# Layer 0's eight experts of 176 channels laid side by side as eleven full chunks

## The chip, the cores and the metric

The kernel runs on one core of one Trainium2 chip. The metric is the device time of one execution in microseconds, the median of several runs. A core has a matrix engine (TensorE, rows PE for matmuls and PEld for weight loads), a vector engine (VectorE, DVE), an activation engine (ScalarE, ACT), GpSimd (POOL) and SyncE (SP), whose queue issues the DMAs.

## What is computed

Four transformer layers on x of shape (2, 512, 256), 1024 tokens of width 256, each layer an attention (or scan) part and a feed-forward part, all in float32. The change touches one part, layer 0's mixture of experts:

```python
logits = flat @ gate_w.T                      # flat: 1024 x 256, 8 experts
probs = softmax(logits); routing_weights, selected = top_k(probs, 2)
gu = einsum('th,eoh->teo', flat, gate_up_proj)   # 176 gate and 176 up channels per expert
gate, up = split(gu, 2)
act = silu(gate) * up                         # t x e x 176
expert_out = einsum('tei,ehi->teh', act, down_proj)
out = einsum('te,teh->th', cw, expert_out)    # cw: 0 for experts not selected
```

Every expert is computed for every token, and the combine weights cw (mostly zero) scale the hidden rows. Layer 2 has a mixture of the same form with 640 channels and ten experts.

## The kernel before

The program is a list of eight parts, one after another, with a barrier between them. Part two is `layer0_experts` (L923), which calls `mixture` (L553 to L873) with eight experts of 176 channels. Layer 2's part calls the same `mixture` with ten experts of 640 channels.

`mixture` keeps hidden channels on the 128 partitions and 512 tokens (a half) on the free axis. An expert's channels are cut into chunks of at most 128 (L550): for 176 channels one of 128 and one of 48. A unit is one chunk and one half of the tokens, so an expert has four units and layer 0 has 32. Per unit:

1. TensorE, gate and up (L723): 12 matmuls of 512 columns. Each product is made of three passes over split operands, `PASSES = [(0, 0), (0, 1), (1, 0)]`, a high part (fp32r) and a low remainder, over two input chunks, once for gate and once for up.
2. ScalarE, `silu` of the gate bank (L782). VectorE multiplies with the up bank into `product` (L838) and, in the same step, with the combine weights into `hidden` (L843).
3. ScalarE copies hidden to its high part (L790), VectorE subtracts to get the low part (L850).
4. TensorE, down (L736): 12 matmuls of 256 columns, four token tiles by three passes, adding up in the four banks `Y` over the whole stage. The four banks are set to zero by a matmul of zeros ahead (L710).

The down product of unit k is issued behind the gate-up group of unit k+2. Beside its own work every step splits one piece of the weights of the chunk two ahead: a ScalarE copy (L639, `high_weights`) and a VectorE subtraction (L644, `low_weights`), one of the two pieces (gate-up, down) per step.

Ahead of the units stand the layer norm and the transposes of x (`Front`), the split of x (L766, L809) and the router: 32 small matmuls (L705), then a chain on VectorE that ends in `combine`. The combine weights are turned by TensorE (L748), copied by ScalarE (L774), stored to DRAM by a DMA (L681) and read back broadcast over 128 partitions (L671), one expert at a time, two buffers. The order on TensorE at the start is written out:

```python
            def step(i, k, seen):
                gate_up(i, k, seen)
                if seen == 0:

                    pe.wait_ge(combine_ready, 1)
                    for t in range(NT):
                        last = pe.transpose(c.bank[2 + t // 4][0:E, (t % 4) * P:(t % 4 + 1) * P],
                                            combine[:, t, :], c.ident[:, :])
                    last.then_inc(combine_turned, 1)
                    pe.wait_ge(combineT_ready, 2)
                if seen >= 2:
                    down(*unit(i, k, 2))
```

The first turn of two experts (eight units) and the last are written out, the two turns between are a loop on each engine (`Fori`). Behind the last unit VectorE adds Y to x in four pieces (L866) and takes the statistics for the next layer norm (L101). SyncE loads two experts' weights at the start of the part and each further expert when its buffer's last piece is split.

Of the kernel before, what the change touches and what calls it, by code (L numbers as in the profile page):

```python
# [19 lines left out]
F32 = mybir.dt.float32  # L20
BF16 = mybir.dt.bfloat16
F16 = mybir.dt.float16
F32R = mybir.dt.float32r
I32 = mybir.dt.int32
ALU = mybir.AluOpType
ACT = mybir.ActivationFunctionType
AX = mybir.AxisListType

P = 128
BATCH, SEQ, D = 2, 512, 256  # L30
TOK = BATCH * SEQ
NT = TOK // P
DC = D // P
# [8 lines left out]
def linker(eng, semaphore):  # L42


    count = [0]

    def link(step):
        count[0] += 1
        step.then_inc(semaphore, 1)
        eng.wait_ge(semaphore, count[0])  # L50

    return link
# [45 lines left out]
def tile_stats(dve, c, t, added, count):  # L98

    dve.wait_ge(added, count)  # L100
    dve.bn_stats(c.stats[:, t, :], c.x[:, t, :])  # L101
# [439 lines left out]
PASSES = [(0, 0), (0, 1), (1, 0)]  # L541
# [375 lines left out]
L0_EXPERTS = Experts(8, 8, 176, 4)  # L917
# [2 lines left out]
MIX_WORDS = 4608  # L920


def layer0_experts(nc, c):  # L923
    mixture(nc, c, "l0f", L0_EXPERTS, c.l0_gate, c.l0_gate_loaded, c.dram["l0_gu"],
            c.dram["l0_down"], c.combine_dram[0:8], SoftmaxRouting())


def layer2_experts(nc, c):
# [761 lines left out]
def channel_tiles(w):  # L1690


    import numpy as np
    out = np.zeros((P, NCH1) + w.shape[1:], w.dtype)
    at = 0
    for m, rows in enumerate(CH_TILES):
        out[:rows, m] = w[at:at + rows]
        at += rows
    return out


def more_layouts(a, o):
    w = a["L1_attn_W_in"]
    o["l1_wz"] = rows_to_partitions(w[:, :INNER])
    o["l1_wx"] = rows_to_partitions(w[:, INNER:2 * INNER + 2 * STATE])
    o["l1_wdt"] = rows_to_partitions(w[:, 2 * INNER + 2 * STATE:])
    o["l1_wout"] = rows_to_partitions(a["L1_attn_W_out"])
    o["l1_norm_w"] = a["L1_attn_norm_w"].reshape(INNER // P, P).T
    o["l1_conv_w"] = channel_tiles(a["L1_attn_conv_w"])
    o["l1_conv_b"] = channel_tiles(a["L1_attn_conv_b"])  # L1710
    o["l1_dt_bias"], o["l1_A_log"], o["l1_D"] = a["L1_attn_dt_bias"], a["L1_attn_A_log"], a["L1_attn_D"]
    o["l1_up"] = rows_to_partitions(a["L1_ffn_up_w"])
    o["l1_down"] = rows_to_partitions(a["L1_ffn_down_w"])
    o["l1_we"] = rows_to_partitions(a["L1_ffn_expert_weight"])
    o["l1_gate"] = rows_to_partitions(a["L1_ffn_gate_w"])
    o["l1_gamma"], o["l1_beta"] = a["L1_ffn_ln_gamma"], a["L1_ffn_ln_beta"]
    o["l3_fc"] = rows_to_partitions(a["L3_ffn_w_fc"].T)
    o["l3_proj"] = rows_to_partitions(a["L3_ffn_w_proj"].T)
    o["l2_wq"] = rows_to_partitions(a["L2_attn_w_q"].T)
    o["l2_q2l"] = a["L2_attn_q_to_latent"].reshape(NH * HD, LATENT).T  # L1720
    o["l2_wk"] = rows_to_partitions(a["L2_attn_w_k_down"].T)
    o["l2_wv"] = rows_to_partitions(a["L2_attn_w_v_down"].T)
    o["l2_vup"] = a["L2_attn_v_up"].transpose(1, 0, 2).reshape(LATENT, D)
    o["l2_wout"] = rows_to_partitions(a["L2_attn_w_out"].T)
    o["l3_wq"] = rows_to_partitions(a["L3_attn_Wq"].reshape(D, -1))
    o["l3_wk"] = rows_to_partitions(a["L3_attn_Wk"].reshape(D, -1))
    o["l3_wv"] = rows_to_partitions(a["L3_attn_Wv"].reshape(D, -1))
    o["l3_wo"] = rows_to_partitions(a["L3_attn_Wo"])
# [623 lines left out]


PARTS = [layer0_attention, layer0_experts, layer1_scan, layer1_mlp, layer2_attention, layer2_experts, layer3_attention, layer3_mlp]


# [43 lines left out]
def rows_to_partitions(w):  # L2400

    return w.reshape(-1, P, w.shape[-1]).transpose(1, 0, 2)
# [8 lines left out]
def layouts(a):  # L2411
    import numpy as np
    o = {"x": a["L0_attn_x"]}
    o["l0_wq"] = rows_to_partitions(a["L0_attn_Wq"])
    o["l0_wk"] = rows_to_partitions(a["L0_attn_Wk"])
    o["l0_wv"] = rows_to_partitions(a["L0_attn_Wv"])
    o["l0_wo"] = rows_to_partitions(a["L0_attn_Wo"])
    o["l0_bo"] = a["L0_attn_bo"]
    o["l0_gate"] = rows_to_partitions(a["L0_ffn_gate_w"].T)
    o["l0_gu"] = gate_up_layout(a["L0_ffn_gate_up_proj"])  # L2420
    o["l0_down"] = a["L0_ffn_down_proj"].transpose(0, 2, 1)
    o["l2_router"] = rows_to_partitions(a["L2_ffn_w_router"].T)
    g = np.concatenate([a["L2_ffn_wg"], a["L2_ffn_sg"]])
    u = np.concatenate([a["L2_ffn_wu"], a["L2_ffn_su"]])
    o["l2_gu"] = gate_up_layout(np.concatenate([g, u], axis=1))
    o["l2_down"] = np.concatenate([a["L2_ffn_wd"], a["L2_ffn_sd"]]).transpose(0, 2, 1)
    more_layouts(a, o)
    return o
# [18 lines left out]
```

## Time and profile before

| what | value |
| --- | --- |
| time, median of 3 runs | 1814.58 us (1812.71 to 1815.88) |
| profiled execution, first to last instruction | 1817.4 us |
| TensorE matmuls, busy | 1530.0 us, 84% |
| VectorE busy | 1030.9 us, 57% |
| ScalarE busy | 770.6 us, 42% |
| layer 0's mixture, first DMA to last statistics | 229.4 to 394.0 us |
| DMA | 72.6 MB, mean 40 GB/s |

The profiled execution has no time of its own beside its span, which is 2.8 us over the median of the runs. Engines work side by side, so busy time is no time lost by itself; what sets the end of a stage is read from waits and from the order in time. Matmuls overlap, so that the "busy" time of a group is a little longer than the distance from its start to the start of the next one. The granted clock is the share of TensorE's full 2.4 GHz.

### The profile page before, as it was taken

The page shows a single profiled execution, that of the slowest core. Times are in us where ns is not written, and L with a number is a line of the kernel's source. Part 1 is how long each engine was busy: PE and PEld are TensorE (multiplying, and loading weights), DVE is VectorE, ACT ScalarE, POOL GpSimd, SP SyncE. Part 2 cuts the span into 40 slices and gives each one's busy share as a digit, 9 for nine tenths or more (in the row PEclk, how much of TensorE's full clock was granted, in tenths as well). Part 3 has the DMA queues.
Part 4 walks back from the last instruction along what each step waited for, and adds up shares of the span by engine and source line. Part 5 has one row for each costly group of instructions (what it writes and reads, how often), then busy time and mean ns, then how long its engine had stood idle before and what let it go on. Part 6 is the DMA issues. An engine that isn't in the chain of part 4 may idle for free. (4 is left out here: it accounts for less than half of the span.)

```text
span 1817.4 us, 27427 instructions
## 1 busy us (share of the span) xinstructions
PE 1530.0 (84%) x9332; PEld 1198.5 (66%) x9332; DVE 1030.9 (57%) x2283; ACT 770.6 (42%) x1782; POOL 182.1 (10%) x566
## 2 busy tenths in 40 slices
PE   5577779989876857767799999999969999999967
PEld 3454457763545724445578888888857888878756
DVE  5678655557575658898456666666653333323334
ACT  3677533325313336676244333433334333333323
POOL 0000000000253000000000000000003333333110
PEclk9899889979796876797699999999988999999998
DMA  7211021100000012110221111111020000000000
GB/s 237 83 56 51 20 84 48 59 1 1 1 1 1 0 49 80 46 46 35 87 73 63 56 56 55 55 55 55 1 116 1 1 1 1 0 0 1 1 1 24
DMA packets 32453, 72.61 MB, mean 40 GB/s; under 512 B 3555, under 2 KB 14179, under 8 KB 30581
## 3 DMA queue, kind: packets, MB, share of 16 engines
q1 hardware_dynamic: 32372, 71.57, 11.2%
q8 instruction: 47, 0.77, 0.2%
q14 instruction: 34, 0.27, 0.0%
HBM read 64.15 MB, written 7.41 MB: 39 GB/s over the span
## 5 line engine op out<-in xcount | busy, mean ns | idle before, releaser
L723 PE MATMUL bank<-layer_experts_x_parts,yer_experts_weight_parts 128*128 128x512 f32 (+1 forms) x1584 | 388.7, 395 | 2.4 <-ACT layer_experts_work L774 2.4
L723 PEld LDWEIGHTS bank<-layer_experts_x_parts,yer_experts_weight_parts 128*128 128x128 f32 (+1 forms) x1584 | 278.9, 182 | 72.2 <-ACT layer_experts_work L774 3.0
L736 PEld LDWEIGHTS bank<-yer_experts_weight_parts,yer_experts_hidden_parts 128*128 128x128 f32 (+1 forms) x1584 | 205.7, 190 | 21.8 <-DVE yer_experts_hidden_parts L850 6.9
L736 PE MATMUL bank<-yer_experts_weight_parts,yer_experts_hidden_parts 128*128 128x256 f32 (+1 forms) x1584 | 212.3, 283 | 5.6 <-DVE yer_experts_hidden_parts L850 5.6
L357 PE MATMUL bank<-ident,layer_attention_work 128*128 128x128 f32 x640 | 147.0, 336 | 82.4 <-DVE layer_attention_work L476 52.9
L838 DVE TENSOR_TENSOR layer_experts_work<-bank,layer_experts_work 128x512 f32<-128x512 f32 (+1 forms) x132 | 91.1, 690 | 184.2 <-ACT layer_experts_work L782 184.2
L357 PEld LDWEIGHTS bank<-ident,layer_attention_work 128*128 128x128 f32 x640 | 81.5, 162 | 147.6 <-ACT layer_attention_work L420 71.6
L782 ACT ACTIVATE layer_experts_work<-bank 128x512 f32<-128x512 f32 (+1 forms) x132 | 78.7, 596 | 185.5 <-PE bank L723 185.5
L430 ACT ACTIVATE layer_attention_work<-bank 128x128 f16<-128x128 f32 (+3 forms) x256 | 112.0, 437 | 94.4 <-PE bank L367 93.5
L790 ACT ACTIVATE yer_experts_hidden_parts<-layer_experts_work 128x512 fp32r<-128x512 f32 (+1 forms) x132 | 83.5, 633 | 155.1 <-DVE layer_experts_work L843 155.1
L470 DVE TENSOR_REDUCE layer_attention_work<-bank 128x1 f32<-128x128 f32 (+3 forms) x256 | 125.0, 488 | 41.4 <-PE bank L350 36.2
L1906 PEld LDWEIGHTS bank<-layer_attention_kv,layer_attention_probs 128*128 128x128 f32 x1024 | 133.1, 191 | 16.0 <-issue 5.2
L1955 ACT ACTIVATE layer_attention_probs<-bank 128x512 f32<-128x512 f32 x128 | 76.4, 597 | 158.5 <-PE bank L1895 156.0
L420 ACT ACTIVATE layer_attention_work<-bank,layer_attention_work 128x128 f32<-128x128 f32 (+3 forms) x256 | 134.4, 525 | 18.7 <-DVE layer_attention_work L470 18.2
L1906 PE MATMUL bank<-layer_attention_kv,layer_attention_probs 128*128 128x129 f32 x1024 | 135.6, 275 | 1.9 <-DVE layer_attention_o_tok L2012 1.6
L1895 PE MATMUL bank<-layer_attention_qT,layer_attention_kT 128*128 128x512 f32 x384 | 129.5, 445 | 1.4 <-DVE layer_attention_kT L1998 1.4
L476 DVE TENSOR_TENSOR layer_attention_work<-bank,layer_attention_work 128x128 f16<-128x128 f32 (+3 forms) x256 | 123.2, 481 | 5.8 <-ACT layer_attention_work L430 3.8
L347 PE MATMUL bank<-layer_attention_big 128*128 128x128 bf16 (+3 forms) x256 | 87.7, 344 | 37.2 <-DMA layer_attention_big<-qk_parts 37.0
L850 DVE TENSOR_TENSOR yer_experts_hidden_parts<-layer_experts_work,yer_experts_hidden_parts 128x512 fp32r<-128x512 f32 (+1 forms) x132 | 91.3, 692 | 36.8 <-ACT yer_experts_hidden_parts L790 31.5
L843 DVE TENSOR_TENSOR layer_experts_work<-layer_experts_work,layer_experts_combine_b 128x512 f32<-128x512 f32 (+1 forms) x132 | 91.3, 692 | 12.2 <-DMA layer_experts_combine_b<-combine_weights 6.6
L367 PEld LDWEIGHTS bank<-layer_attention_qkv,layer_attention_work 128*128 128x128 f16 x1280 | 83.0, 109 | 8.7 <-DVE layer_attention_work L476 2.1
L367 PE MATMUL bank<-layer_attention_qkv,layer_attention_work 128*128 (+1 forms) x1280 | 81.9, 194 | 1.6 <-DVE layer_attention_work L476 1.6
(289 smaller groups left out, 2246.1 us busy)
## 6 DMA issues: line engine op xcount, KB each, us to landing
layer_experts_ring<-in_l_gu SPq DMA_DIRECT2D x10, 1280.0 KB, 5.8
layer_attention_big<-qk_parts SPq DMA_DIRECT2D x128, 96.0 KB
layer_experts_combine_b<-combine_weights SPq DMA_DIRECT2D x18, 512.0 KB, 3.8
layer_experts_ring<-in_l_down SPq DMA_DIRECT2D x10, 640.0 KB, 7.1
qk_parts<-layer_attention_big SPq DMA_DIRECT2D x8, 768.0 KB, 6.3
layer_attention_big<-qk_parts SPq DMA_DIRECT2D x64, 64.0 KB
layer_experts_ring<-in_l_gu SPq DMA_DIRECT2D x8, 352.0 KB, 4.2
layer_attention_wq<-in_l_wq SPq DMA_DIRECT2D x1, 2048.0 KB, 9.8
```

Of the source, the lines that this page charges most:

```text
L357: last = pe.transpose(T_BANKS[k % 2][:, m * P:(m + 1) * P], probs[:, k % 2, m * P:(m + 1) * P], c.ident)
L367: last = pe.matmul(C_BANKS[k // QTOK][:, at:at + PARTS3 * HD], p[:, k % 2, m * P:(m + 1) * P], v_parts[:, b * SEQT + m, bass.ds(h, 1), :, ...
L420: act.activation(probs[:, k % 2, 0:n], S_BANKS[k % 4][:, 0:n], ACT.Exp, bias=negmax[:, k % 4:k % 4 + 1], accum_out=rowsum[:, k // QTOK, b ...
L430: act.activation(hi[:, k % 2, 0:n], T_BANKS[k % 2][:, 0:n], ACT.Copy)\
L470: dve.tensor_reduce(negmax[:, at], S, AX.X, ALU.max, negate=True)\
L476: dve.tensor_tensor(lo[:, k % 2, 0:n], T_BANKS[k % 2][:, 0:n], hi[:, k % 2, 0:n], ALU.subtract).then_inc(s["lo_ready"], 1)
L723: last = pe.matmul(c.bank[2 * (k % 2) + m][0:rows, :], split_weights(ch, 0, a)[:, kk, m, :], x_parts[:, b, kk, half * 512:(half + 1) * 512 ...
L736: last = pe.matmul(Y[t // 2][:, (t % 2) * D:(t % 2 + 1) * D], hidden_parts[0:rows, a, k % 2, q * P:(q + 1) * P], split_weights(k // 2, 1, ...
L843: dve.tensor_tensor(hidden[0:rows, k % 2, :], product[0:rows, k % 2, :], combine_b[0:rows, s, half * 512:(half + 1) * 512], ALU.mult).then ...
L850: dve.tensor_tensor(hidden_parts[0:rows, 1, k % 2, :], hidden[0:rows, k % 2, :], as_f32(hidden_parts[0:rows, 0, k % 2, :]), ALU.subtract)\
L1895: last = pe.matmul(bank[3 + v % 2][:, :], kT[:, b, x, m * P:(m + 1) * P], qT[:, b, y, j, :], start=(p == 0), stop=(p == len(PASSES) - 1))
L1906: last = pe.matmul(O[i // 2][:, i % 2, :], probs[:, v % 4, i * P:(i + 1) * P], kv[:, b, m, L3D:2 * L3D + 1], start=(m == 0 and i % 2 == 0) ...
```

## The change

`layer0_experts` gets a body of its own in place of the call of `mixture`. The 8 x 176 = 1408 hidden channels are laid side by side and cut into eleven chunks of exactly 128, which cross the borders of experts; `more_layouts` lays the arrays out so on the host. A unit is again one chunk and one half: 22 units. Since a chunk can hold rows of two experts, the combine weights are broadcast per run of rows (`pieces`), into three buffers. The differences in the order of work:

- all weights are loaded at the start, by eight DMAs in four groups; none is loaded later, and nothing is a loop
- `product` has four buffers, and hidden is made two steps behind its product; the down product of unit k stands behind the gate-up group of unit k+3
- both pieces of a chunk's weights are split in one step, in every second step
- no matmuls of zeros: the first down product of each bank starts it
- the transposes of the combine weights go to two of the banks Y and stand behind the second gate-up group, and TensorE does not wait for their copies there

```diff
+L0_INTER = 176
+L0_CHUNKS = 8 * L0_INTER // P
+L0_LOADS = [slice(0, 1), slice(1, 3), slice(3, 7), slice(7, L0_CHUNKS)]
+
 def layer0_experts(nc, c):
-    mixture(nc, c, "l0f", L0_EXPERTS, c.l0_gate, c.l0_gate_loaded, c.dram["l0_gu"],
-            c.dram["l0_down"], c.combine_dram[0:8], SoftmaxRouting())
...
+    NCH, E, SLOTS, LAG = L0_CHUNKS, 8, 5, 3
...
+    product = [m.rearrange("p k n -> p (k n)") for m in (c.l0_wq, c.l0_wk, c.l0_wv, c.l0_wo)]
+    hidden = c.part_sb("hidden", [P, 2, 512])
+    combine_b = c.part_sb("combine_b", [P, 3, TOK])
...
+    def pieces(n):
+        row, end = n * P, (n + 1) * P
+        while row < end:
+            e = row // L0_INTER
+            stop = min(end, (e + 1) * L0_INTER)
+            yield e, row - n * P, stop - row
+            row = stop
...
+    def chunk_at(k):
+        ch = k // 2 + 2
+        return ch if k % 2 == 0 and ch < NCH else None
...
+        def _(sp):
+            for i, group in enumerate(L0_LOADS):
+                sp.dma_start(raw_gu[:, group, :], c.dram["l0_gu"][group].rearrange("a p n -> p a n"))\
+                    .then_inc(wts_loaded[i], 16)
+                sp.dma_start(raw_down[:, group, :], c.dram["l0_down"][group].rearrange("a p n -> p a n"))\
+                    .then_inc(wts_loaded[i], 16)
+            sp.wait_ge(s["combineT_ready"], 2)
+            sp.dma_start(c.combine_dram[0:E], combineT[0:E, :]).then_inc(s["combine_stored"], 16)
+            sp.wait_ge(s["combine_stored"], 16)
+            for n in range(NCH):
+                if n >= 3:
+                    sp.wait_ge(s["hidden_ready"], 2 * (n - 3) + 2)
+                for e, row, rows in pieces(n):
+                    sp.dma_start(combine_b[row:row + rows, n % 3, :],
+                                 c.combine_dram[e].unsqueeze(0).to_broadcast([rows, TOK]))\
+                        .then_inc(combine_loaded[n], 16)
...
+        def _(pe):
...
+            for k in range(NU + LAG):
+                if k < NU:
+                    if k == 1:
+                        pe.wait_ge(s["exp_wanted"], 1)
+                    gate_up(k)
+                if k == 1:
+                    pe.wait_ge(s["combine_ready"], 1)
+                    for t in range(NT):
+                        last = pe.transpose(Y[2 + t // 4][0:E, (t % 4) * P:(t % 4 + 1) * P],
+                                            combine[:, t, :], c.ident)
+                    last.then_inc(s["combine_turned"], 1)
+                if k >= LAG:
+                    if k == LAG + 1:
+                        pe.wait_ge(s["combineT_ready"], 2)
+                    down(k - LAG)
...
+        def _(act):
...
+            for k in range(NU + 2):
+                if k < NU:
+                    act.wait_ge(s["gate_up_done"], k + 1)
+                    if k >= 2:
+                        act.wait_ge(s["product_ready"], k - 1)
+                    act.activation(silu[:, k % 2, :], bank[2 * (k % 2)][:, :], ACT.Silu)\
+                        .then_inc(s["silu_done"], 1)
+                    if k == 1:
+                        combine_rows()
+                    if chunk_at(k) is not None:
+                        high_weights(act, chunk_at(k))
+                if k >= 2:
+                    high_hidden(k - 2)
...
+        def _(dve):
...
+            for k in range(NU + 2):
+                if k < NU:
+                    product_of(k)
+                    if chunk_at(k) is not None:
+                        low_weights(dve, chunk_at(k))
+                if k >= 2:
+                    hidden_of(k - 2)
+                    low_hidden(k - 2)
...
 def more_layouts(a, o):
+    gu = a["L0_ffn_gate_up_proj"].reshape(8, 2, L0_INTER, D).transpose(1, 0, 2, 3)
+    gu = gu.reshape(2, L0_CHUNKS, P, DC, P).transpose(1, 4, 3, 0, 2)
+    o["l0_gu"] = gu.reshape(L0_CHUNKS, P, DC * 2 * P)
+    o["l0_down"] = a["L0_ffn_down_proj"].transpose(0, 2, 1).reshape(L0_CHUNKS, P, D)
```

`high_hidden(k)` waits for the down product of unit k-2, whose buffer it takes; `high_weights` of a chunk from the sixth on waits for the down products of the chunk five back; gate-up group k waits for the product of unit k-2.

## Rows read from the trace of the kernel before

**Rows 1.** Waits, 262 to 384 us: who waited for whom, us in total, times, longest.

```profile
PEld bank L736 <- issue: 4.9, 14, 0.4
```

**Rows 2.** Windows, TensorE: stretch, length, busy (matmuls), granted clock, DMA share, GB/s.

```profile
229.50:233.00 3.50, 0.00 (x0) 0.52 0.71 174
240.00:246.60 6.60, 6.60 (x23) 0.50 0.00 0
256.00:258.40 2.40, 0.00 (x0) 1.00 0.84 325
258.40:300.00 41.60, 41.57 (x232) 1.00 0.17 52
437.50:440.50 3.00, 0.00 (x0) 1.00 0.00 0
441.50:444.50 3.00, 3.00 (x5) 0.50 0.00 0
```

**Rows 3.** Order in time, TensorE, layer 0, one expert: start, us, what.

```profile
264.16 2.91 PE L723 MATMUL bank<-layer_experts_x_parts,yer_experts_weight_parts 128*128 128x512 f32 x12
...
281.65 0.64 PE L723 MATMUL bank<-layer_experts_x_parts,yer_experts_weight_parts 128*128 128x512 f32 x2
```

**Rows 4.** Order in time, layer 2's mixture, one unit, all engines.

```profile
1009.86 2.91 PE L723 MATMUL bank<-layer_experts_x_parts,yer_experts_weight_parts 128*128 128x512 f32 x12
...
1012.61 1.59 PE L736 MATMUL bank<-yer_experts_weight_parts,yer_experts_hidden_parts 128*128 128x256 f32 x12
1012.80 0.60 ACT L782 ACTIVATE layer_experts_work<-bank 128x512 f32<-128x512 f32 x1 [1.47 <-PE bank L723]
1013.30 0.63 ACT L639 ACTIVATE yer_experts_weight_parts<-layer_experts_ring 128x512 fp32r<-128x512 f32 x1
1013.43 0.69 DVE L838 TENSOR_TENSOR layer_experts_work<-bank,layer_experts_work 128x512 f32<-128x512 f32 x1 [1.37 <-ACT layer_experts_work L782]
...
1014.04 2.91 PE L723 MATMUL bank<-layer_experts_x_parts,yer_experts_weight_parts 128*128 128x512 f32 x12
1014.16 0.69 DVE L843 TENSOR_TENSOR layer_experts_work<-layer_experts_work,layer_experts_combine_b 128x512 f32<-128x512 f32 x1
1014.77 0.69 DVE L644 TENSOR_TENSOR yer_experts_weight_parts<-layer_experts_ring,yer_experts_weight_parts 128x512 fp32r<-128x512 f32 x1
1014.89 0.63 ACT L790 ACTIVATE yer_experts_hidden_parts<-layer_experts_work 128x512 fp32r<-128x512 f32 x1 [0.96 <-DVE layer_experts_work L843]
1015.55 0.69 DVE L850 TENSOR_TENSOR yer_experts_hidden_parts<-layer_experts_work,yer_experts_hidden_parts 128x512 fp32r<-128x512 f32 x1
```

**Rows 5.** Order in time, the start of layer 0's mixture.

```profile
242.20 1.87 PE L710 MATMUL bank<-zerob 128*128 128x512 bf16 x4
...
243.51 4.61 PE L723 MATMUL bank<-layer_experts_x_parts,yer_experts_weight_parts 128*128 128x512 f32 x12
...
247.96 1.04 PE L748 MATMUL bank<-ident,layer_experts_work 128*8 128x128 f32 x8
...
250.18 1.28 ACT L782 ACT_TABLE_LOAD   x1
...
256.29 0.69 DVE L843 TENSOR_TENSOR layer_experts_work<-layer_experts_work,layer_experts_combine_b 128x512 f32<-128x512 f32 x1 [3.50 <-DMA layer_experts_combine_b<-combine_weights]
...
258.43 1.70 PE L736 MATMUL bank<-yer_experts_weight_parts,yer_experts_hidden_parts 128*128 128x256 f32 x12 [2.44 <-DVE yer_experts_hidden_parts L850]
```

**Rows 6.** Order in time, the end of layer 0's mixture.

```profile
385.13 3.22 PE L736 MATMUL bank<-yer_experts_weight_parts,yer_experts_hidden_parts 128*128 128x256 f32 x24
...
388.05 0.68 DVE L850 TENSOR_TENSOR yer_experts_hidden_parts<-layer_experts_work,yer_experts_hidden_parts 48x512 fp32r<-48x512 f32 x1 [0.70 <-ACT yer_experts_hidden_parts L790]
...
388.79 1.90 PE L736 MATMUL bank<-yer_experts_weight_parts,yer_experts_hidden_parts 48*128 48x256 f32 x12 [0.44 <-DVE yer_experts_hidden_parts L850]
...
390.73 0.69 DVE L866 TENSOR_TENSOR x<-x,bank 128x512 f32<-128x512 f32 x1
```

**Rows 7.** Windows, the load of layer 2's first experts: busy by engine, clock, DMA share, GB/s.

```profile
891.00:903.00 12.00, 8.72 (x39) 7.88 (x40) 8.53 (x25) 6.12 (x12) 0.00 (x0) 0.54 0.83 316
```

155 lines of the change are left out of this document (added).

## The prediction

> **What bounds the kernel now.** The whole kernel runs eight parts one after another behind barriers, and the change touches only layer 0's mixture of experts, so the whole-kernel shares say little; I read that stretch alone. First the waits between 262 and 384 us, the steady part of this stage: those of ScalarE and VectorE cost nothing, so the reader is to look for TensorE's, and the only one is its own "issue" gap, for no engine [rows 1]. Then the busy time of TensorE in windows: 41.57 of 41.60 us at a granted clock of 1.00 [rows 2]. So from about 258 us on TensorE sets the pace, and what counts is how many units it runs and how long one takes. Then the order in time: four units of layer 0 (one expert: two halves of a full chunk, two of a 48-row chunk) take 281.65 - 264.16 = 17.49 us, 4.37 us each [rows 3]. Layer 2 runs the same code with full chunks only, and a unit there takes 1014.04 - 1009.86 = 4.18 us, 2.75 of it gate and up (to 1012.61), 1.43 down [rows 4]. A 48-row unit is thus no cheaper than a full one. Last the two ends, where TensorE is not the bound: the start, where the first down product waits for the combine weights [rows 5], and the end, where the chain of the last unit runs alone [rows 6].
>
> **The body.** Before: 8 experts x 2 chunks x 2 halves = 32 units. After: 11 chunks x 2 halves = 22. I count from the first down product. Before, it starts at 258.43 with three gate-up groups done [rows 5]; call T the start of the down group that follows the last gate-up group: 385.13 [rows 6], so the 29 remaining gate-up groups took 126.70 us. After, four gate-up groups lie ahead of the first down product (LAG is 3), 18 remain, 18 x 4.18 = 75.24 us. The body gives -51.46 us. I take 4.18 without doubt in its size: same engine operations, same shapes, same layout of weights in the buffer, rows 4.
>
> **The start.** The four matmuls of zeros go. The first gate-up group then starts where they did, 242.20 instead of 243.51, 1.31 earlier. It waits for the same two pieces as before, the first ones split, and I take them as not late 1.31 us sooner (if they are, the gain here is lost, and the gate group ends where it did). The granted clock is 0.50 (1.2 of 2.4 GHz) until at least 246.6 [rows 2], I take 246.8. Before, the group ran 3.29 us at half clock and 1.16 at full until the transposes, 2.8 us of work at full clock; started at 242.20 it has done 4.6/2 = 2.3 by 246.8 and ends at 247.3. But the transposes of the combine weights now stand behind a second gate-up group: 247.3 + 2.75 = 250.05 instead of 247.96 [rows 5]. +2.10 us on the path transposes, two copies, store, broadcast, hidden, its high and low part, first down product, which took 258.43 - 247.96 = 10.47 us (256.29 for hidden) and does so again: the first broadcast covers one expert's 128 rows as before. ScalarE must be free when the transposes end (1.04 later, 251.1): it has behind the first group a table load of 1.28 us, Silu 0.60, one chunk's two copies 0.97 and Silu again, 247.3 + 3.5 = 250.8, in time. So the first down product starts at 260.53. Bounds: if the clock is full from the outset the first group is 2.3 us shorter, -0.2 us; if the five broadcasts now queued together (1.57 MB for 1.05) land as one, 0.52 MB at 0.31 MB per us [rows 7] more, 1.7 us, +3.8 us.
>
> **The clock.** The third and fourth gate-up groups run 251.1 to 256.8, and then TensorE idles to 260.53: 3.7 us, where it idled 2.44 before [rows 5]. At 2.4 us idle the clock stayed 1.00 (256.0 to 258.4). After an idle stretch of 3.0 us from 437.5 on it was found at 0.50 for 3 us with matmuls running, and in the idle stretch from 229.5 to 233.0 it was at 0.52 before work came back [rows 2]. 3.7 us is nearer to these, so I take one such stretch, the 3.0 us with its edges 3.4, at half clock: a loss of 1.7 us. Ends: 0, and half of the 6.6 us stretch at 240, 3.3 us. The Trainium skill, "TensorE: Matmul & The Clock Gate", Part 1, says that the array drops to half its clock after idling and returns after sustained work, which speaks against a change that lengthens an idle stretch; by it the term is 1.7, by the nearest row on the other side (the 2.4 us idle) it is 0. The trace agrees with the rule at 437.5.
>
> **The waits inside the body.** Hidden of unit k-2 is now made in step k, behind unit k's product, and in even steps behind both splits of a chunk's weights; its down product comes one group of TensorE later. From rows 4, with T the start of a down group: Silu at T+0.19, product T+0.82, the next independent VectorE operation 0.61 after a 512-wide one and 0.35 after a 256-wide one. Split of gate-up T+1.43 (ScalarE's copy is done at T+1.32), split of down T+2.04, hidden T+2.39; its high part 0.73 later, its low part 0.66 after that, T+3.78, and TensorE 0.74 behind the start of the low part (388.05 to 388.79) [rows 6]: T+4.52. TensorE wants it at T+4.18. The wait is 0.34 us, and a down group that starts out of a wait takes 1.70 instead of 1.59 [rows 4, 5], 0.45 together. Before, nothing waited here: hidden was made in its own step ahead of the splits. Odd steps have no splits: low part out at T+3.6, in time. Chunks 4 to 10 are split in steps k = 4 to 16: 7 waits, +3.15 us, +0.11 for the first group out of its wait. Ends: 0 if the operations overlap better than here; 7 x 0.81 = 5.7 if none overlaps (each step 0.04 after the end of the last).
>
> **The end.** Before: T = 385.13, last down product 388.79 = T+3.66, third addition into x at 390.73 = T+5.60 [rows 6]. After, at T of unit 21, hidden of 19, 20 and 21 are all unmade. VectorE: product T+0.82, hidden 19 T+1.43, high 2.16, low 2.82, down T+3.56; hidden 20 T+3.43, high 4.16, low 4.82; hidden 21 T+5.43, high 6.16 (its buffer is free once down 19 is through at T+5.25), low 6.82, last down product T+7.56, third addition 1.94 later as before, T+9.50. +3.90 us. Nothing covers it: TensorE has only four short groups there. Ends: 3 and 4.5.
>
> **What costs nothing.** Loads: eight DMAs on SyncE's queue from the stage's start at 229.4, 4.3 MB, moved by about 245 at the rate of 316 GB/s that layer 2's load shows [rows 7], before the combine weights need the queue at 252; chunk 0 is first and smaller than before. Cover gone: see the slow rival. Then 18 broadcasts instead of 8, 5.8 MB instead of 4.2: three buffers deep, each asked for when the chunk three back is through, so about 17 us ahead of its use, against 6 us from store to use at the start [rows 5]. GpSimd's memset goes; nobody waited for it. Four product buffers: the product of unit k waits for hidden k-4, long done. More semaphores to clear at the barrier: nothing seen for either number of them.
>
> **Sum.** -51.46 + 2.10 + 1.70 + 3.15 + 0.11 + 3.90 = -40.50. The profiled span is 1817.4 us, the median of the three runs 1814.58, so the profile is 0.16% long and the terms can stand unscaled: 1814.6 - 40.5 = 1774.1 us. What lies behind the stage starts earlier by as much; where the clock's falls then lie in layers 1 and 2 is open, and I give that the spread of the runs before, +-3 us (no change could be told within 0.2%, 3.6 us).
>
> **Rivals.** (A) *The buffers hide it*: no waits in the body and no fall of the clock: +3.15 and +1.70 go, 1769.2. For it: the sum is made of offsets of 0.3 us, and the clock stayed up once. Against it: rows 2 at 437.5. 22%. (B) *Issue gaps*: TensorE's queue gaps of 0.35 us (14 in 4.9 us) [rows 1] appear at down groups of 48 rows; if they come from the written-out code and not the shape, 44 groups x 0.35 = +15.4, 1789.5. Against it: the loop's instructions show them like the others, layer 2 has none. 6%. (C) *The ends cost more*: broadcasts land as one, two stretches at half clock, waits of 0.81: +1.7 +1.6 +2.5, 1779.9. 18%. (D) *Slower than before*: the weights' loads, now all queued ahead of the store of the combine weights on SyncE's queue, hold it. They have 22.7 us before it starts to matter (229.4 to 252.1); it decides once 4.3 MB take 22.7 + 40.5 = 63 us, under 69 GB/s, and at 60 GB/s (72 us) the time is 1774.1 + 49 = 1823. Against it: 316 GB/s in rows 7. 3%. (E) The change is not what it says (units not 22): the loops run to NU = 22, 1%. My forecast: 50%.
>
> **How the numbers follow.** 1774.1 is the likeliest case, own range 1771 to 1777. For 8 in 10: below it reaches A less 1.5 of the later layers' play, 1767.5; above it reaches C, 1780.5. B, D, E and the far edges stay out. Slower holds D and half of E; within 0.2% next to nothing; all else is faster by some 2.2%.
>
> **What would show it.** TensorE with 264 + 264 matmuls in the stage; units of 4.18 us in steps 17 to 21 and pairs of 8.8 us up to 16, with VectorE's low part of hidden named as releaser seven times; first down product near 260.5 behind an idle of 3.7 us and a granted clock of 0.50 for 3.4 us after it; last down product 7.6 us behind the last gate-up group; the stage's last addition near 350. I am wrong if a broadcast ends TensorE's wait in the body, if units are 4.37 or more with "issue" behind them, or if a later layer is longer by more than 3 us.

## The result: 2.4% faster, and the profile after

The changed kernel takes 1773.53 us (median of 4 runs, 1770.85 to 1775.34) against 1815.23 us (1812.71 to 1824.80) of the kernel before, a ratio of 0.9761 with a 95% interval of 0.9732 to 0.9789. That is 41.7 us less; the forecast was 40.5 us less, 1774.1.

The profiled execution of the changed kernel spans 1771.4 us (its own time is 1773.1, 1.7 over the span), that of before 1817.4, 46.0 us less. I measure the stage from the issue of its first weight DMA to the third addition of Y into x: before from 229.37 to 390.73, 161.36 us; after from 227.36 to 347.84, 120.48 us. So the stage gave 40.88 us, against 40.50 forecast. The other 5.1 us lie outside it, 2.0 in the attention ahead, which no edit touches. Over all profiles of this study the part of the span outside the stage runs from 1644 to 1656 us, and the profiled execution of before has the longest of it. So the stage's length is what the experiments are read by.

Times on the page of after are 2.01 us early against before's, since the stage starts at 227.36. First its start, in order of time (start, us, what), answering to [rows 5]:

```profile
240.12 8.00 PE L1042 MATMUL bank<-layer_experts_x_parts,layer_experts_wt_parts 128*128 128x512 f32 x24
...
241.44 1.28 ACT L1106 ACT_TABLE_LOAD   x1
...
247.96 1.03 PE L1068 MATMUL bank<-ident,layer_experts_work 128*8 128x128 f32 x8
...
250.13 0.33 SPq L1014 DMA_DIRECT2D combine_weights<-layer_experts_work  x1
...
256.67 0.69 DVE L1152 TENSOR_TENSOR layer_experts_hidden<-l_wq,layer_experts_combine_b 128x512 f32<-128x512 f32 x1 [2.62 <-DMA layer_experts_combine_b<-combine_weights]
...
258.81 2.93 PE L1053 MATMUL bank<-layer_experts_wt_parts,yer_experts_hidden_parts 128*128 128x256 f32 x12 [4.32 <-DVE yer_experts_hidden_parts L1158]
...
261.53 3.21 PE L1042 MATMUL bank<-layer_experts_x_parts,layer_experts_wt_parts 128*128 128x512 f32 x12
...
264.58 1.59 PE L1053 MATMUL bank<-layer_experts_wt_parts,yer_experts_hidden_parts 128*128 128x256 f32 x12
```

Moved by 2.01, the first gate-up group starts at 242.13 (forecast 242.20), the transposes at 249.97 (250.05), the first down product at 260.82 (260.53). It is preceded by 4.32 us of idling, and it takes 2.93 us, not 1.70: the clock. TensorE's windows (stretch, length, busy, granted clock, DMA share, GB/s), answering to [rows 2]:

```profile
245.50:254.50 9.00, 8.98 (x44) 1.00 0.20 53
254.50:258.40 3.90, 0.00 (x0) 1.00 0.90 220
258.80:261.80 3.00, 2.99 (x13) 0.50 0.48 156
262.50:300.00 37.50, 36.87 (x205) 1.00 0.18 57
```

Behind 3.9 idle microseconds stand 3.0 us of matmuls at a granted clock of 0.50, 1.2 of 2.4 GHz. Then the waits between 262 and 338 us (who waited for whom, us, times, longest), answering to [rows 1]: no "issue" row is left, and TensorE now does wait for VectorE, seven times.

```profile
PEld bank L1053 <- DVE yer_experts_hidden_parts L1158: 4.1, 7, 0.6
...
PE bank L1053 <- DVE yer_experts_hidden_parts L1158: 1.1, 7, 0.2
```

In order of time, two units out of the middle, an odd and an even step, answering to [rows 3, 4]. The group behind the wait starts 3.07 us after its gate-up group, the free one 2.75 after its own:

```profile
274.78 2.91 PE L1042 MATMUL bank<-layer_experts_x_parts,layer_experts_wt_parts 128*128 128x512 f32 x12
277.85 1.69 PE L1053 MATMUL bank<-layer_experts_wt_parts,yer_experts_hidden_parts 128*128 128x256 f32 x12 [0.16 <-DVE yer_experts_hidden_parts L1158]
279.38 2.91 PE L1042 MATMUL bank<-layer_experts_x_parts,layer_experts_wt_parts 128*128 128x512 f32 x12
282.13 1.60 PE L1053 MATMUL bank<-layer_experts_wt_parts,yer_experts_hidden_parts 128*128 128x256 f32 x12
```

And VectorE's side of one such wait, where T is 282.13: hidden at T+2.37, its high part T+3.09, its low part T+3.75, down product T+4.50, against 2.39, 3.12, 3.78 and 4.52 forecast.

```profile
284.50 0.69 DVE L1152 TENSOR_TENSOR layer_experts_hidden<-l_wv,layer_experts_combine_b 128x512 f32<-128x512 f32 x1
285.22 0.63 ACT L1098 ACTIVATE yer_experts_hidden_parts<-layer_experts_hidden 128x512 fp32r<-128x512 f32 x1 [1.47 <-DVE layer_experts_hidden L1152]
285.88 0.69 DVE L1158 TENSOR_TENSOR yer_experts_hidden_parts<-layer_experts_hidden,yer_experts_hidden_parts 128x512 fp32r<-128x512 f32 x1 [0.70 <-ACT yer_experts_hidden_parts L1098]
...
286.63 1.69 PE L1053 MATMUL bank<-layer_experts_wt_parts,yer_experts_hidden_parts 128*128 128x256 f32 x12 [0.16 <-DVE yer_experts_hidden_parts L1158]
```

Last the end, answering to [rows 6]: three down products out of waits, the last 7.55 us behind T = 338.56 (7.56 forecast).

```profile
338.56 1.59 PE L1053 MATMUL bank<-layer_experts_wt_parts,yer_experts_hidden_parts 128*128 128x256 f32 x12
342.12 1.69 PE L1053 MATMUL bank<-layer_experts_wt_parts,yer_experts_hidden_parts 128*128 128x256 f32 x12 [1.97 <-DVE yer_experts_hidden_parts L1158]
344.11 1.69 PE L1053 MATMUL bank<-layer_experts_wt_parts,yer_experts_hidden_parts 128*128 128x256 f32 x12 [0.30 <-DVE yer_experts_hidden_parts L1158]
346.11 1.70 PE L1053 MATMUL bank<-layer_experts_wt_parts,yer_experts_hidden_parts 128*128 128x256 f32 x12 [0.30 <-DVE yer_experts_hidden_parts L1158]
```

### The profile page after: what moved, and what is told of

Read it like the earlier page. It is cut to its first block and busy times, and to the rows that moved or that the text cites. A ratio compares the mean times of both kernels' runs of the same rounds, so it can differ in the third digit from the quotient of the medians.

```text
span 1771.4 us, 26745 instructions
## 1 busy us (share of the span) xinstructions
PE 1474.3 (83%) x9088; PEld 1167.7 (66%) x9088; DVE 1005.6 (57%) x2243; ACT 756.5 (43%) x1752; POOL 182.4 (10%) x565
## 5 line engine op out<-in xcount | busy, mean ns | idle before, releaser
L723 PE MATMUL bank<-layer_experts_x_parts,yer_experts_weight_parts 128*128 128x512 f32 x1200 | 292.4, 393 | 1.2 <-ACT layer_experts_work L774 1.2
L723 PEld LDWEIGHTS bank<-layer_experts_x_parts,yer_experts_weight_parts 128*128 128x128 f32 x1200 | 220.1, 189 | 43.6 <-ACT layer_experts_work L774 1.5
L736 PEld LDWEIGHTS bank<-yer_experts_weight_parts,yer_experts_hidden_parts 128*128 128x128 f32 x1200 | 156.9, 191 | 10.9 <-DVE yer_experts_hidden_parts L850 3.4
L736 PE MATMUL bank<-yer_experts_weight_parts,yer_experts_hidden_parts 128*128 128x256 f32 x1200 | 159.6, 283 | 2.8 <-DVE yer_experts_hidden_parts L850 2.8
L838 DVE TENSOR_TENSOR layer_experts_work<-bank,layer_experts_work 128x512 f32<-128x512 f32 x100 | 69.1, 691 | 135.4 <-ACT layer_experts_work L782 135.4
L782 ACT ACTIVATE layer_experts_work<-bank 128x512 f32<-128x512 f32 x100 | 59.7, 597 | 139.6 <-PE bank L723 139.6
L790 ACT ACTIVATE yer_experts_hidden_parts<-layer_experts_work 128x512 fp32r<-128x512 f32 x100 | 63.3, 633 | 113.2 <-DVE layer_experts_work L843 113.2
L850 DVE TENSOR_TENSOR yer_experts_hidden_parts<-layer_experts_work,yer_experts_hidden_parts 128x512 fp32r<-128x512 f32 x100 | 69.3, 693 | 25.1 <-ACT yer_experts_hidden_parts L790 20.5
L2153 PEld LDWEIGHTS bank<-layer_attention_qT,layer_attention_kT 128*128 128x128 f32 x384 | 65.9, 191 | 19.2 <-issue 10.5
```

The source lines that it names most:

```text
L723: last = pe.matmul(c.bank[2 * (k % 2) + m][0:rows, :], split_weights(ch, 0, a)[:, kk, m, :], x_parts[:, b, kk, half * 512:(half + 1) * 512 ...
L736: last = pe.matmul(Y[t // 2][:, (t % 2) * D:(t % 2 + 1) * D], hidden_parts[0:rows, a, k % 2, q * P:(q + 1) * P], split_weights(k // 2, 1, ...
L2153: last = pe.matmul(bank[3 + v % 2][:, :], kT[:, b, x, m * P:(m + 1) * P], qT[:, b, y, j, :], start=(p == 0), stop=(p == len(PASSES) - 1))
```

## The experiments

All in one table first, in microseconds from the stage's first weight DMA. "Second down" is the start of the second group of down products, so the column before it shows the clock's cost: 4.3 us apart at full clock. "Last G" is the down group behind the last gate-up group. A (1) stands beside the time of a single run; the others are medians of 4, before's of 7. Single times carry the 12 us by which the rest of the kernel scatters, so of those kernels only the stage is compared.

| kernel | transposes | first down | second down | behind last G | stage | time, median |
| --- | --- | --- | --- | --- | --- | --- |
| before | 18.59 | 29.06 | 33.36 | 155.76 | 161.36 | 1815.5 (7 runs) |
| after | 20.60 | 31.45 | 37.22 | 111.20 | 120.48 | 1773.5 |
| e1_halves88 | 18.62 | 28.87 | 33.18 | 151.34 | 156.75 | 1806.2 (1) |
| e2_split_behind | 20.53 | 31.00 | 36.83 | 107.89 | 118.28 | 1764.2 (1) |
| e3_turn_early | 17.79 | 28.63 | 32.91 | 106.97 | 116.25 | 1763.6 (1) |
| e4_filler | 20.62 | 30.85 | 35.12 | 109.15 | 119.25 | 1771.7 (1) |
| e5_after_again | 20.50 | 30.65 | 36.47 | 110.49 | 119.77 | 1774.2 |
| e6_packed_only | 17.81 | 28.47 | 35.54 | 110.79 | 116.22 | 1768.8 |
| e7_lag4 | 20.57 | 30.76 | 35.03 | 101.91 | 111.20 | 1761.1 |
| e8_best | 17.59 | 29.39 | 33.57 | 100.45 | 108.27 | 1756.8 |
| e9_product3 | 20.56 | 30.81 | 36.62 | 110.67 | 119.95 | 1771.6 (1) |
| e10_combine2 | 20.55 | 31.17 | 36.95 | 111.02 | 120.30 | 1767.7 (1) |

The changed kernel profiled a second time (e5) shows the scatter of a stage: 0.7 us, nearly all of it in the landing of the first broadcast. From the issue of the store to the first hidden the traces show 6.54 us (after), 6.17 (e2), 6.55 (e3), 5.93 (e4), 5.86 (e5), 6.22 (e6), 5.89 (e7), 6.57 (e8), 5.95 (e9), 6.33 (e10).

**Does a unit cost the same whatever its rows?** The kernel before with 88 + 88 rows:

```diff
+        if inter == 176:
+            self.chunks = [(0, 88), (88, 88)]
...
-    DMAS = 2 + (1 if chunks[-1][1] != P else 0)
+    DMAS = 2
...
+        if ex.inter == 176:
+            sp.dma_start(down[0:88, :, :],
+                         rows.rearrange("(k p) n -> p k n", p=88)).then_inc(weights_loaded[s], 16)
+            return
```

> The kernel before, with each of layer 0's experts cut into 88 + 88 rows in place of 128 + 48: still 32 units, as many instructions. Stage length (first weight DMA to third addition of Y into x) was 161.4 us before, 120.5 after. Theory (a unit costs the same whatever its rows; the gain is 32 units against 22): stage between 156 (the 0.35 us gaps of the 48-row down groups are gone, units of 4.18) and 161.4; 167 if every partial down group has such a gap. Rival (TensorE is charged by rows, or the gain came from somewhere else than the count of units): units of 88 rows take visibly less than 4.18 us, near 4.18 x 88/128 = 2.9, stage near 120.

Measured: stage 156.75 us. In order of time, one unit:

```profile
265.42 2.95 PE L729 MATMUL bank<-layer_experts_x_parts,yer_experts_weight_parts 128*88 128x512 f32 x12
268.20 1.60 PE L742 MATMUL bank<-yer_experts_weight_parts,yer_experts_hidden_parts 88*128 88x256 f32 x12
269.64 2.95 PE L729 MATMUL bank<-layer_experts_x_parts,yer_experts_weight_parts 128*88 128x512 f32 x12
```

A unit of 88 rows takes 4.22 us, one of 128 rows 4.18. That the cost goes by rows is refuted. And the waits of this kernel between 258 and 375 us hold no "issue" row: the gap of 0.35 us belongs to groups of 48 rows. What makes it there stays open. So of the 51.5 us of the body 11 x 4.18 = 46.0 are the count of gate-up groups behind the first down product, 29 against 18, and 29 x 0.19 = 5.5 the dearer units of before; with 88 rows 29 groups take 151.34 - 28.87 = 122.47 us, so 4.2 of the 5.5 go with the 48 rows.

**Do the splits make the seven waits?** The two lines are put behind hidden and its parts, on ScalarE and VectorE alike:

```diff
-                    if chunk_at(k) is not None:
-                        low_weights(dve, chunk_at(k))
                 if k >= 2:
                     hidden_of(k - 2)
                     low_hidden(k - 2)
+                if k < NU and chunk_at(k) is not None:
+                    low_weights(dve, chunk_at(k))
```

> The changed kernel, with the splits of a chunk's weights behind hidden and its two parts in each even step, on ScalarE and VectorE; nothing else. Theory (the splits ahead of hidden are what makes TensorE wait in seven steps, 0.42 us each): the seven waits are gone, all units 4.18, stage 117.6 us against 120.5. Rival (the waits come from the depth of the order, hidden two steps back with the down product three back, whatever stands ahead): waits stay in steps 4 to 16, 120.5.

Measured: from the second down product to the last one in the body 107.89 - 36.83 = 71.06 us, which is 17 x 4.18 exactly; with the waits it was 73.98 (after) and 74.02 (e5). TensorE's windows:

```profile
263.00:338.00 75.00, 75.00 (x430) 1.00 0.17 57
343.90:344.30 0.40, 0.40 (x4) 0.50 0.00 0
```

The seven waits are gone, 2.9 us, and the rival with them. The stage is only 118.28, not 117.6, because in this execution the clock fell to 0.50 in the last waits of the stage (the second row): third addition 10.4 us behind the last G instead of 9.3. It fell there in e4 too (10.1), and in no other profile of this order.

**What sets the first down product?** Transposes and copies behind the first gate-up group:

```diff
-                if k == 1:
+                if k == 0:
                     pe.wait_ge(s["combine_ready"], 1)
...
-                    if k == 1:
+                    if k == 0:
                         combine_rows()
```

> The changed kernel, with the transposes of the combine weights and their copies behind the first gate-up group in place of the second. Theory (the chain transposes, copies, store, broadcast sets the first down product): transposes 2.7 us earlier, first down product 2.7 earlier, TensorE idle before it 1.6 instead of 4.3 us, so the clock stays at 1.00: stage 116.3. If the clock falls all the same: 117.8. Rival (the loading of the broadcasts ends it, which starts no earlier because something else holds SyncE's queue): no change, 120.5.

Measured: 116.25. Transposes 2.81 us earlier, first down product 2.82, and its group 1.70 us long again:

```profile
246.80 8.43 PE L1042 MATMUL bank<-layer_experts_x_parts,layer_experts_wt_parts 128*128 128x512 f32 x36
256.85 1.70 PE L1053 MATMUL bank<-layer_experts_wt_parts,yer_experts_hidden_parts 128*128 128x256 f32 x12 [1.62 <-DVE yer_experts_hidden_parts L1158]
258.39 2.91 PE L1042 MATMUL bank<-layer_experts_x_parts,layer_experts_wt_parts 128*128 128x512 f32 x12
```

The chain from the transposes sets it, and the clock stays up over 1.62 us of idling. That both moves are 2.8 us is in part luck: the first broadcast took as long as in after (6.55 and 6.54 us). Against e5, where it took 5.86, the transposes are 2.71 us earlier and the first down product 2.02.

**Is it the idle stretch that drops the clock?** The chain is left as it is and the stretch filled:

```diff
+                    if k == LAG:
+                        for _ in range(14):
+                            pe.matmul(Y[0][:, :], c.zerob[:, 0:P], c.zerob[:, :], start=True, stop=False,
+                                      skip_group_check=True)
                     down(k - LAG)
```

> The changed kernel, with 14 matmuls of zeros (512 columns, bf16) between the fourth gate-up group and the first down product, where TensorE is idle for 4.3 us. They take 3.0 us at full clock. Theory (the idle stretch is what drops the clock): granted clock stays 1.00, first down group 1.6 to 1.7 us long instead of 2.93, stage 119.0. Rival (the clock falls for another cause, or would have fallen later anyway): the first down group stays near 2.9, stage 120.5.

Measured: 119.25. In order of time:

```profile
259.51 3.19 PE L1076 MATMUL bank<-zerob 128*128 128x512 bf16 x14
263.38 1.69 PE L1053 MATMUL bank<-layer_experts_wt_parts,yer_experts_hidden_parts 128*128 128x256 f32 x12 [0.67 <-DVE yer_experts_hidden_parts L1162]
264.91 2.91 PE L1042 MATMUL bank<-layer_experts_x_parts,layer_experts_wt_parts 128*128 128x512 f32 x12
```

First to second down product 4.27 us, against 5.77 (after) and 5.82 (e5): 1.5 us is the price of the clock, and the idling is its cause. The stage's length would not show it by itself: the first broadcast came 0.6 us sooner than in after, and the end took 0.8 us longer, where the clock fell as in e2. The Trainium skill, "TensorE: Matmul & The Clock Gate", Part 1, says that the array's clock is halved after idling and comes back under sustained work. The traces agree: in after it was 0.50 behind 4.3 us of idling and 1.00 again from 262.5 on, and in e3 it stayed at 1.00 over 1.6 us of idling.

**The packing alone, and the depth of the order.** On one chip with the changed kernel: first the packing with before's order (e3's edit, and in VectorE's and ScalarE's loops hidden and its parts as in the old `step`, down product two back; shown for VectorE). It still differs from before in more than the packing: all weights are loaded at the start, both pieces of a chunk are split in one step, TensorE does not wait for the copies of the combine weights, and the matmuls of zeros are gone:

```diff
-    NCH, E, SLOTS, LAG = L0_CHUNKS, 8, 5, 3
+    NCH, E, SLOTS, LAG = L0_CHUNKS, 8, 5, 2
...
-            for k in range(NU + 2):
+            for k in range(NU + 1):
+                if k >= 1:
+                    low_hidden(k - 1)
                 if k < NU:
                     product_of(k)
+                    hidden_of(k)
                     if chunk_at(k) is not None:
                         low_weights(dve, chunk_at(k))
-                if k >= 2:
-                    hidden_of(k - 2)
-                    low_hidden(k - 2)
```

> The changed kernel once more, so that the next three can be set against it on one chip. Stage 120.5 us, ratio to the kernel before 0.977.

> The packing alone: eleven full chunks, but the order of the kernel before (hidden made in its own step ahead of the splits, down product two groups behind, transposes behind the first gate-up group). Theory (the packing is worth more than the whole change, and the change's own order loses some of it again at the start, in seven waits and at the end): first down product 2.7 us earlier but only three gate-up groups ahead of it and the clock falls in 4.1 us of idling, no waits in the body, last down product 3.7 us behind the last gate-up group: stage 115.2 us against 120.5 (113.7 if the clock stays), time about 5 us below the changed kernel. Rival (the deeper order pays for itself, since it fills the wait for the combine weights with a fourth gate-up group): stage 120.5 or more.

Then one constant of the changed kernel, `LAG = 4`:

> The changed kernel with one constant changed: the down product four gate-up groups behind (LAG 4 in place of 3). Theory: a fifth gate-up group fills the idle stretch ahead of the first down product (4.3 to about 1.4 us), the clock stays up, the seven waits are covered by a whole group, the end stays as it is (last down product 7.6 us behind the last gate-up group): stage 111.9 us, 8.6 below the changed kernel. Rival (buffers: with two hidden buffers ScalarE waits for down products one group later and gives the gain back): 117 or more, with ScalarE waiting for TensorE's down groups.

And all of it together: `LAG = 4`, e3's edit, a third buffer for hidden's parts (`k % 3`, from a smaller work area), and the last hidden units caught up, on ScalarE as on VectorE:

```diff
...
-    hidden_parts = c.part_sb("hidden_parts", [P, 2, 2, 512], F32R)
+    hidden_parts = c.part_sb("hidden_parts", [P, 2, 3, 512], F32R)
...
+    def hidden_at(k):
+        if k >= 19:
+            return {19: [17, 18], 20: [19], 21: [20, 21]}[k]
+        return [k - 2] if k >= 2 else []
...
-                if k >= 2:
-                    hidden_of(k - 2)
-                    low_hidden(k - 2)
+                for j in hidden_at(k):
+                    hidden_of(j)
+                    low_hidden(j)
```

> All in one: LAG 4, transposes behind the first gate-up group, three buffers for hidden's parts, and hidden caught up from two steps back to its own step over the last three steps. Theory: TensorE never idles from the first gate-up group to the last down product; stage 108.8 us, 11.7 below the changed kernel, time near 1762, ratio to the kernel before about 0.971. Rival (the catching up puts two hidden chains into one step and ScalarE or VectorE becomes late): waits of TensorE in the last steps, stage 111 to 113.

Measured against 1815.5 us of before (7 runs): e5 0.9781 (0.9746 to 0.9816), e6 0.9751 (0.9728 to 0.9775), e7 0.9710 (0.9686 to 0.9735), e8 0.9692 (0.9662 to 0.9722). The intervals of e5 and e6 overlap, so that the packing with before's order beats the whole change is shown by the stages, 116.2 against 119.8, and only suggested by the times. Of its gain, 0.8 us is that of the missing matmuls of zeros (transposes at 17.81 instead of 18.59). e7 (1759.7 to 1766.1) and e8 (1755.0 to 1764.7) lie below every run of e5 (1768.9 to 1779.1).

e6's stage is 116.2 where 115.2 was expected: TensorE stood at half clock for longer than I had taken.

```profile
258.53 2.93 PE L1053 MATMUL bank<-layer_experts_wt_parts,yer_experts_hidden_parts 128*128 128x256 f32 x12 [4.18 <-DVE yer_experts_hidden_parts L1158]
261.26 4.51 PE L1042 MATMUL bank<-layer_experts_x_parts,layer_experts_wt_parts 128*128 128x512 f32 x12
265.60 1.60 PE L1053 MATMUL bank<-layer_experts_wt_parts,yer_experts_hidden_parts 128*128 128x256 f32 x12
```

7.07 us from first to second down product where 4.3 is the full clock's: 2.8 us, not 1.5. In e7 only 0.95 us of idling is left ahead of the first down product, and the body takes 101.91 - 35.03 = 66.88 us, 16 x 4.18 exactly: one group more between the low part and its down product covers the splits. ScalarE was not late. In e8 TensorE has no wait for an engine from the second gate-up group on:

```profile
245.44 11.17 PE L1048 MATMUL bank<-layer_experts_x_parts,layer_experts_wt_parts 128*128 128x512 f32 x48
256.45 1.59 PE L1059 MATMUL bank<-layer_experts_wt_parts,yer_experts_hidden_parts 128*128 128x256 f32 x12
...
327.51 7.35 PE L1059 MATMUL bank<-layer_experts_wt_parts,yer_experts_hidden_parts 128*128 128x256 f32 x60
```

Four gate-up groups in a row, then the first down product with no idle time ahead, and at the end five down groups in 7.35 us.

**The buffers.** Three product buffers for four, and two of combine weights for three:

```diff
-                if k >= 4:
-                    dve.wait_ge(s["hidden_ready"], k - 3)
-                dve.tensor_tensor(product[k % 4], bank[2 * (k % 2) + 1][:, :], silu[:, k % 2, :],
+                if k >= 3:
+                    dve.wait_ge(s["hidden_ready"], k - 2)
+                dve.tensor_tensor(product[k % 3], bank[2 * (k % 2) + 1][:, :], silu[:, k % 2, :],
...
```

```diff
-                if n >= 3:
-                    sp.wait_ge(s["hidden_ready"], 2 * (n - 3) + 2)
+                if n >= 2:
+                    sp.wait_ge(s["hidden_ready"], 2 * (n - 2) + 2)
...
```

> The changed kernel with three product buffers in place of four. Theory (the product of unit k would wait for hidden k-3, which the step before has made): nothing waits, stage 120 us as in the two profiles of the changed kernel (120.5 and 119.8). Rival (the fourth buffer carries part of the gain): VectorE's products wait for hidden in every step and the stage is longer than 121.

> The changed kernel with two buffers of broadcast combine weights in place of three, so that chunk 2's two broadcasts are no longer queued behind the first three but wait for hidden of chunk 0. Theory (a third buffer is not needed in the body, 13 us ahead of use against 5 to 7 us for a broadcast; at the start the two extra broadcasts share the DMA engines with the first and cost it 0.4 us): hidden of unit 0 6.1 instead of 6.5 us behind the store's issue, stage 0.4 below the changed kernel's, near 119.7. Rival (the broadcasts are late in the body with two buffers): VectorE waits for them and the stage is over 121.

Measured: 119.95 and 120.30, both between the two profiles of the changed kernel (119.77 and 120.48). The fourth product buffer and the third broadcast buffer carry nothing of the gain. My reason for the first broadcast's 6.54 us in the profile of after fell: with the two extra broadcasts out of its way it took 6.33, and with them in the way it took anything from 5.86 to 6.57 in the other traces. It is scatter of the load; what varies in it stays open.

## Why the forecast held, step by step

- **The body, -51.46.** Right, and by its mechanism: 22 units of 4.18 us. Layer 2's full-chunk unit was the right row to price it by. e1 adds what the sum did not need to know, that 88 rows cost as much as 128.
- **The start, +2.10.** Measured +2.39. The transposes came within 0.1 us of the forecast; the chain behind them took 10.85 us and not 10.47, a load that scatters by 0.7. ScalarE's order was no question: its table load stands at 241.44, ahead of its wait for the first gate-up group, and not behind it as I had counted.
- **The clock, +1.70.** Right in kind, 1.5 measured by e4 (1.59 in the profile together with the 0.11 of a group out of a wait). The idle stretch was 4.32 us long and not 3.7. The clock fell about 0.1 us before work came back, and the half-clock matmuls ended 3.3 us after that. The size of this term is not settled by the length of the idle stretch alone: it was 2.8 in e6 for nearly the same one. Had the clock fallen in the changed kernel as in e6, the stage would have been 1.3 us longer; five of the six profiles with such a stretch show 1.5 to 1.6.
- **The waits, +3.15.** Seven, as counted, in steps 4 to 16, 73.98 - 71.06 = 2.92 us, 0.42 each for 0.45.
- **The end, +3.90.** Measured 9.28 - 5.60 = 3.68. The chain was right to 0.01 us; the sum had taken over 1.94 us for the last down group and the addition, but before's last group was 1.90 long [rows 6], the new one is 1.70. The 48 rows are not the reason: the granted clock fell to 0.50 inside before's last group, as TensorE's windows of before show (columns as in [rows 2]). Up to the fall its matmuls start 0.12 us apart, as in groups of 128 rows.

```profile
388.80:390.00 1.20, 1.20 (x10) 1.00 0.00 0
390.10:390.60 0.50, 0.50 (x4) 0.50 0.00 0
```

- **What costs nothing.** The loads and broadcasts held nobody up in the body. Sum of the stage: -51.46 + 2.39 + 1.59 + 2.92 + 3.68 = -40.88. The misses of the four small terms, +0.29, -0.22, -0.23 and -0.22, partly cancel, and the stage of one kernel scatters by 0.7 us, so that the stage came within 0.4 us is in part luck; the 51 us and the signs and kinds of the other terms are not.
- **The rest of the kernel.** I had set 2.8 us between profile and median and +-3 us for the later layers. The changed kernel's profiled execution takes 1.7 us more than its span; if before's does too, as the runs of before beside the experiments do (1814.09 for a span of 1812.4), it took 1819.1, 3.9 us above the median, and 5.1 us of the profiles' difference lie outside the stage. The medians agree with the stage to 0.8 us, so this did no harm; it would have had I forecast the span. Of the parts of the kernel behind the stage none is more than 0.5 us longer than before, so that the sign named for being wrong there did not show.

The rivals: A (no waits, no fall) is refuted by the seven waits and the row at 0.50. B (issue gaps from written-out code) is refuted, none is left in 44 groups, and e1 ties them to 48 rows. C's upper sizes did not come. D did not come: the weights' loads had landed at 243.6, before the combine weights were stored at 250.13. E did not come: TensorE ran 264 + 264 matmuls in the stage.

What the forecast did not say, though its own terms did: +2.10, +1.70, +3.15 and +3.90 are prices of the new order of work, 10.9 us, and what that order earns is one gate-up group moved into the wait for the combine weights, one unit of 4.18. The clock's part of it is not due to the deeper order: e6 pays 2.8 us for it with hidden and the down product as before. In before TensorE waited 1.22 us for the copies of the combine weights, behind the transposes, and then 2.44 us ahead of the first down product; in e6, where it does not wait for the copies, it idles 4.18 us in one piece. e6 shows the balance (116.2 with before's order, 119.8 with the new one, on one chip), and e8 what was left in the stage, 119.8 - 108.3 = 11.5 us.

## What to carry to other kernels

When TensorE is the bound, count its groups and price one from a stage that already runs the new shape; here that one product gave 51 us, and all the rest of the sum took 11 back. Then write each engine's order down with offsets from the same T: a low part ready at T+4.5 for a group due at T+4.18 is a wait in every such step, and one more group between producer and consumer (`LAG = 4`) removes it for the price of one constant. A deeper order must be paid back at the end: catch up in the last steps, or the whole depth runs alone there.

## What the runs showed of the hardware that I had not expected

- A down group whose operands have 48 rows starts with a gap of 0.35 us at its weight load; with 88 rows (e1) and 128 rows there is none.
- Ahead of the first down product the clock fell in all six profiles with 3.63 to 4.32 us of idling there (after, e2, e5, e6, e9, e10), and in none of the six with 2.44 us or less. The fall cost 1.5 to 1.6 us in five of them and 2.8 in e6, whose idle stretch of 4.18 us was not the longest. At the end of the stage, where TensorE idles 1.97 us ahead of a down group, the clock fell inside that group in e2 and e4, and in after, e3, e5, e9 and e10 it stayed up.
- The granted clock also falls while TensorE is busy without a break: in after it was 0.50 from 238.5 to 244.5, and had been 1.00 from 235.7 to 237.8. The fall stands in the midst of the 32 router matmuls of 8 columns each, which ran from 235.61 to 240.27.
